# One order of stages exchanged for another on the four engines of a decoder's front

**Profiler page.** One profiled execution on the slowest core, in us unless ns is written; L12 is line 12 of the kernel. 1 busy time (PEld: TensorE's weight loads), 2 busy tenths in 40 slices (PEclk: granted clock), 3 DMA queues, 4 the chain that ended last, 5 costly groups with the idle time before them and its releaser, 6 DMA issues. The chain is left out here.

```text
span 1265.5 us, 26244 instructions; the slowest of 8 cores (1231.7 to 1265.5 us)
## 1 busy us (share of the span) xinstructions
PE 1201.2 (95%) x10962; PEld 762.0 (60%) x10962; DVE 751.9 (59%) x1539; ACT 746.7 (59%) x1733; POOL 118.5 (9%) x262
## 2 busy tenths in 40 slices
PE   6999999999999999999999999999996699999997
PEld 4576566656755665666666556656653366656663
DVE  2665777556675666765566656656656554354534
ACT  3665676566665666765666756656657353554543
POOL 2100110011011001100110110011000020102020
PEclk9987889679997988996799969878978699999999
DMA  5300000000000000000000000000000000000000
GB/s 120 124 9 7 1 3 10 7 1 3 10 7 3 10 8 1 3 10 8 1 3 9 8 3 9 8 1 1 2 1 4 1 3 4 6 4 5 2 4 5
DMA packets 21591, 13.48 MB, mean 11 GB/s; under 512 B 9312, under 2 KB 19744, under 8 KB 21472
## 3 DMA queue, kind: packets, MB, share of 16 engines
q1 hardware_dynamic: 21472, 11.80, 3.7%
HBM read 11.52 MB, written 0.26 MB: 9 GB/s over the span
## 5 line engine op out<-in xcount | busy, mean ns | idle before, releaser
L368 PE MATMUL banks<-Kbd_front,qT_front 32*128 32x512 f32 x512 | 319.3, 732 | 2.1 <-ACT V_front L410 2.1
L438 DVE TENSOR_REDUCE m_front<-banks 128x4 f32<-128x512 f32 x256 | 176.9, 691 | 190.2 <-PE banks L374 98.9
L418 ACT ACTIVATE PT_front<-banks 128x512 f32<-128x512 f32 x256 | 149.3, 591 | 79.7 <-PE banks L380 76.5
L415 ACT ACTIVATE zels_front<-zels_front 128x512 f32<-128x512 f32 x256 | 159.2, 625 | 53.0 <-DVE zels_front L440 52.3
L380 PE MATMUL banks<-ident,zels_front 128*128 128x128 f32 x1024 | 187.5, 321 | 1.1 <-ACT zels_front L415 1.0
L440 DVE TENSOR_TENSOR zels_front<-banks,m_front 128x512 f32<-128x512 f32 x256 | 177.0, 691 | 8.7
L380 PEld LDWEIGHTS banks<-ident,zels_front 128*128 128x128 f32 x1024 | 141.0, 166 | 52.6 <-issue 36.3
L605 ACT ACTIVATE rstd_front<-banks,eps 128x128 f32<-128x128 f32 x160 | 58.5, 366 | 106.7 <-PE banks L744 62.1
L368 PEld LDWEIGHTS banks<-Kbd_front,qT_front 32*128 32x128 f32 x512 | 81.8, 206 | 46.6 <-issue 27.8
L388 PE MATMUL banks<-PT_front,V_front 128*32 128x128 f32 x2048 | 78.7, 297 | 0.6
L371 PEld LDWEIGHTS banks<-causal_qk,ident_bf 32*32 32x32 bf16 x512 | 12.6, 89 | 110.0 <-issue 110.0
(11 more groups left out here) (312 smaller groups left out, 1958.0 us busy)
## 6 DMA issues: line engine op xcount, KB each, us to landing
x_front<-in_xT_dram SPq DMA_DIRECT2D x32, 64.0 KB, 2.7
ctxT_front<-in_ctxT_dram SPq DMA_DIRECT2D x32, 48.0 KB, 1.8
mask_u_front<-in_key_mask_dram SPq DMA_DIRECT2D x32, 16.0 KB, 3.1
x_all<-in_w_r_dram SPq DMA_DIRECT2D x2, 256.0 KB, 9.7
w_q<-in_w_q_dram SPq DMA_DIRECT2D x1, 512.0 KB, 6.2
w_k<-in_w_k_dram SPq DMA_DIRECT2D x1, 512.0 KB, 7.3
w_v<-in_w_v_dram SPq DMA_DIRECT2D x1, 512.0 KB, 8.1
w_o_t<-in_w_o_t_dram SPq DMA_DIRECT2D x1, 512.0 KB, 8.1
```

Of the source, the lines that this page charges most:

```text
L368: mm(out[:, :], n.qT[rows, :], n.Kbd[rows, :, :], start=True, stop=False)
L415: act.activation(n.zels[:, u, :], n.zels[:, u, :], ACT.Exp, scale=-1.0).then_inc(ph.act[s], ph.AC.step(s, f"{t}P{u}"))
L418: act.activation(n.PT[:, u, :], n.bank[u % 2][:, :], ACT.Copy).then_inc(ph.act[s], ph.AC.step(s, f"{t}PT{u}"))
L438: dve.tensor_reduce(top, scores, AX_X, ALU.min).then_inc(ph.dve[s], ph.DV.step(s, f"{t}max{u}"))
```

**Old kernel.**

- time, median of 3 runs: 1315.04 us (1268.39, 1326.93, 1315.04)
- the profiled execution: span of the slowest core (5): 1265.5 us
- spans of the eight cores in it: 1231.7 to 1265.5 us
- TensorE busy: 1201.2 us, 95%
- VectorE busy: 751.9 us, 59%
- ScalarE busy: 746.7 us, 59%
- GpSimd busy: 118.5 us, 9%
- last variance matmul of the front (L744) starts: 961.8 us

**Task.**

```
def min_gru(x, Wg, bg, Wv, bv, Wd, bd):
    g = linear(x, Wg, bg)
    v = linear(x, Wv, bv)
    d = linear(x, Wd, bd)
    x_scan = jax.nn.sigmoid(g) * jnp.tanh(v)
    a = 0.001 + 0.998 * jax.nn.sigmoid(d)
    ...
    _, h = jax.lax.associative_scan(comb, (a, x_scan), axis=1)
    return h
...
        x = x + min_gru(rmsnorm(x, w_rms_mix), Wg, bg, Wv, bv, Wd, bd)
        x = x + sliding_attn(rmsnorm(x, w_rms_attn), Wqkv, Wo)
        x = x + glu_ffn(rmsnorm(x, w_rms_ffn), Wgate, Wup, Wout)
        return x
...
    x = _layernorm(x + _L0_attn_ref(x, ...), axis=-1)
    x = _layernorm(x + _L0_xattn_ref(x, ctx_768, mask_BxS2_bf1, ...), axis=-1)
    x = _layernorm(x + _L0_ffn_ref(x, L0_ffn_w1, L0_ffn_b1, L0_ffn_w2, L0_ffn_b2), axis=-1)
```

**Change tried.** The four lists of `ORDER` are replaced. Each engine has the same stages of the same lanes in the same rounds, and for one lane they stand in the same order. Only how the lanes are interleaved differs. The three long lists are replaced from their first line to their last; of them the heads and the ends are shown, and GpSimd's new list is shown whole. Nothing else in the kernel changes.

```diff
--- before.py
+++ after.py
@@ -116,46 +116,46 @@
 
 
 ORDER = {
+    "pool": (
+        "0100112323231023010011232323102301001123232310230100112323231023010011232323102301001123232310230100"
+        "1123232310230100112323231023"
+    ),
     "pe": (
-        "0011020001301123110010123010221010233210130302213213021321031320120320321201032131013223001130011020"
-        "1210301301302210320132130123221303231232320233120032023110301231003101203110012101032210210331203132"
-        "2101320330121200331012321320203211300231123003210123120301302210320132130123221303231232320233120032"
...
+        "0101010001010121001301203110012101320210230123103312213023103010221031032312123002321313001212303021"
+        "0321120301023021302130213123212033231232320233100232032101301231001301203110012101320210230123103312"
+        "2130231030102210310323121230023213130012123030210321120301023021302130213123212033231232320233100232"
...
     ),
     "act": (
-        "0010120013010123100111230002120101323121032203313021212303212033032121020311031320011030112002011013"
-        "1032200331212123023132302232123303321002231013030210131010023011011210322010321321023133202301310220"
...
+        "0101010001100102113001023011011213022010331221230313230021031022332113230120302101201331203010212103"
+        "1030220133212102323133202322123303312002302113300102113001023011011213022010331221230313230021031022"
+        "3321132301203021012013312030102121031030220133212102323133202322123303312002302113300102113001023011"
...
     ),
     "dve": (
-        "0010100210130123121302012312320330120123103100112020311203123013202103123021332023130210230131200310"
-        "1201312030231123022103201320313100121302103101202310231230322133202133202313021023013120031012013120"
-        "3023112302210320132031310012130210310120231023123032213320213320231302102301312003101201312030231123"
...
-        "231023123032213320213320231322332323"
-    ),
-    "pool": (
-        "0100213123230123010011232233012301001123223301230100112322330123010011232233012301001123223301230100"
-        "1123223301230100112322330123"
+        "0010110010101120032312132020132031203131001120320311012032130212303221332023130223130201230131200130"
+        "1201132003231213202013203120313100112032031101203213021230322133202313022313020123013120013012011320"
+        "0323121320201320312031310011203203110120321302123032213320231302231302012301312001301201132003231213"
...
+        "321302123032213320231302231322332323"
     ),
 }
```

More of the change, by code:

```diff
@@ new lines @@
+        "0321120301023021302130213123212033231232320233100232032101301231001301203110012101320210230123103312"
+        "2130231030102210310323121230023213130012123030210321120301023021302130213123212033231232320233100232"
+        "0321013012310013012031100121013202102301231033122130231030102210310323121230023213130012123030210321"
+        "1203010230213021302131232120332312323202331002320321013012310013012031100121013202102301231033122130"
+        "2310301022103103231212300232131300121230302103211203010230213021302131232120332312323202331002320321"
@@ new lines @@
+        "0130123100130120311001210132021023012310331221302310301022103103231212300232131300121230302103211203"
+        "0102302130213021312321203323123232023310023203210130123100130120311001210132021023012310331221302310"
+        "3010221031032312123002321313001212303021032112030102302130213021312321203323123232023310023203210130"
+        "1231001301203110012101320210230123103312213023103010221031032312123002321313001212303021032112030102"
+        "3021302130213123212033231232320233100232032101301231001301203110012101320210230123103312213023103010"
@@ L132 @@
+        "220131032312123002321313001212303021032112030102302130213213123223323232322332323233"
     ),
     "act": (
-        "0010120013010123100111230002120101323121032203313021212303212033032121020311031320011030112002011013"
-        "1032200331212123023132302232123303321002231013030210131010023011011210322010321321023133202301310220"
-        "3312130231200230112103312003121021031032200331212123023132302232123303321002231013030210131010023011"
-        "0112103220103213210231332023013102203312130231200230112103312003121021031032200331212123023132302232"
@@ L138 @@
[L138 to L142, removed]
@@ L143 @@
-        "0331200312102103103220033121212302313230223212330332100223101303021013101002301101121032201032132102"
-        "3133202301310220331213023120023011210331200312102103103220033121212323323223232333223233"
+        "0101010001100102113001023011011213022010331221230313230021031022332113230120302101201331203010212103"
+        "1030220133212102323133202322123303312002302113300102113001023011011213022010331221230313230021031022"
+        "3321132301203021012013312030102121031030220133212102323133202322123303312002302113300102113001023011"
@@ new lines @@
+        "0112130220103312212303132300210310223321132301203021012013312030102121031030220133212102323133202322"
+        "1233033120023021133001021130010230110112130220103312212303132300210310223321132301203021012013312030"
+        "1021210310302201332121023231332023221233033120023021133001021130010230110112130220103312212303132300"
+        "2103102233211323012030210120133120301021210310302203312121023231332023221233033120023021133001021130"
+        "0102301101121302201033122123031323002103102233211323012030210120133120301021210310302201332121023231"
@@ L145 @@
+        "3320232212330331200230211330010211300102301101121302201033122123031323002103102233211323012030210120"
+        "1331203010212103103022013321210232313320232212330331200230211330010211300102301101121302201033122123"
+        "0313230021031022332113230120302101320131203010212103103022013321212323332232223333223233"
     ),
     "dve": (
-        "0010100210130123121302012312320330120123103100112020311203123013202103123021332023130210230131200310"
-        "1201312030231123022103201320313100121302103101202310231230322133202133202313021023013120031012013120"
@@ L159 @@
+        "2020132031203131001120320311012032130212303221332023130223130201230131200130120113200323121320201320"
+        "3120313100112032031101203213021230322133202313022313020123013120013012011320032312132020132031203131"
+        "0011203203110120321302123032213320231302231302012301312001301201132003231213202013203120313100112032"
+        "0311012032130212303221332023130223130201230131200130120113200323121320201320312031310011203203110120"
+        "321302123032213320231302231322332323"
     ),
```

**Effect.** New time over old: 1.0075, so slower.

The changed kernel is slower by 0.75%: the ratio to the kernel before is 1.0075, with a 95% interval of 1.0049 to 1.0102. In some executions of any of these kernels the cores of one half of the chip run at a lower clock, and all ratios and comparisons here leave those executions out. The medians of all 21 executions of each kernel, 1266.65 us now and 1269.38 us before, stand the other way round, so the sign of so small a difference hangs on what is left out. On 1265 us, 0.75% is 9.5 us. The median of 1315.04 us from three executions of before was high: 1315.04 and 1326.93 us are the two longest of the 21.

A forecast was written before the change was run, and what follows sets the result against it. TensorE was taken to bound the kernel to about 962 us. Idle time, start and clock summed to some -3 to +12 us on 1265.5 us; the forecast, 1300 us, range 1255 to 1332, rested on the earlier runs' band.

The forecast's parts named there:

- The number, taken from the scatter of earlier times: Whole kernel: 1300 us expected, in the same band as the kernel before, whose runs lie between 1268 and 1327 us.
- the prediction's own sum: Whole kernel: -5 to +23 us together, some -3 to +12 us with half given back, on a span of 1265.5 us.
- That TensorE bounds the front, and that the lanes keep their pairing: First input to about 962 us: TensorE bounds, busy 928.5 of 945 us; lanes stay in two pairs half a round apart.
- The order's own cost as idle time alone: TensorE idle time: rounds gain at most some 5 us or lose 5 to 15; the start loses up to 8.
- The draining window: From 872 us: it holds 8.8 of TensorE's 16.5 us of idle time, counted as idle time to be won or lost.
- The clock gives half of the loss back because the engine idles more: TensorE's clock: added idle stretches are partly given back by a higher clock, about half of 10 us lost.
- The two windows: Two 105 us windows: clock 0.92 beside 102.92 busy us, 0.80 beside 104.88, read as higher clock where TensorE idles more.
- That the slowest core follows the others: Across cores: the prediction gave no separate term for the slowest core, and set its sum on a span of 1265.5 us.
- The strongest rival: Late VectorE reductions or scan stall TensorE 4 us more in eight rounds, clock returning nothing: +32 us, 1332 us; slower 0.18.

**Why the prediction was wrong, and where it was right.**

The prediction was called no change and given as 1300 us beside a median of 1315.04 us before, which as a ratio is 1.1% faster. Measured was 0.75% slower, with an interval that leaves out 1. The time itself, 1266.65 us, lies inside the range of 1255 to 1332 us.

The main cause of the loss is the new order's own cost on TensorE, in waits and in longer busy time. With score matmuls that read all 128 rows of the array and not 32, a stand-in that held the clock at full speed, the front took 862.2 us in the new order and 838.9 in the old (mean of the eight cores, in short the mean core), 23.3 us more. Two things hid most of it: the clock gave back about 7 us, and the slowest core, which sets the time, lost less than the others.

**The number, taken from the scatter of earlier times: this step failed.** 1300 us is the middle of the band of 1268 to 1327 us in which three executions of the kernel before lay. It did not come from the prediction's own sum, which was -3 to +12 us, more loss than gain. Two of the three turned out to be the longest of 21 executions, whose median is 1269.38 us. So the number stood 15 us below the median that it is compared with, while the sum pointed the other way. The measured ratio is worth +9.5 us, inside that sum, but in part by luck, as the terms show.

**That TensorE bounds the front, and that the lanes keep their pairing: right.** TensorE is busy for 922 of 945 us after the change too. The distance was read wrongly: the second pair begins its rounds about a quarter of a round behind the first (30.2 of 116.0 us), and not half a round.

**The order's own cost as idle time alone, 5 to 15 us in the rounds and up to 8 at the start: the idle time right, the busy time left out.** At full clock the idle time of TensorE in the front grew by 10.7 us in the mean of eight cores, well inside the 5 to 23 us. The other half of the 23.3 us is busy time of the same matmuls, which the sum put at nothing. One piece of it is shown: a variance matmul behind a wait is on record with 0.49 us and without the wait with 0.39, since its weight load no longer runs beside the work ahead. The start cost 1.8 us in the first round, the second round 2.7 us, five more 2.5 us each, and the last 6.1. The cause of a part was shown: stages stand on TensorE a place too early behind a late producer. With one TensorE stage put back by one place, together with GpSimd's old list, a round went from 104.27 to 103.42 us, 0.85 of the 2.5 us. The other 1.65 us, nearly all of them busy time, stay open.

**The draining window, seen only as room for a gain: right by luck.** At full clock the last round takes 127.0 against 121.0 us, and 124.1 with the old lists in the last round alone, so the order loses there. In the measured kernels that round of the mean core became 1.1 us shorter, since it stood at half clock for 23.9 us and no longer for 39.2.

**The clock gives half of the loss back because the engine idles more: right in direction, wrong in reason.** With the real score matmuls the front of a mean core is 16.5 us longer and not 23.3, so 7 us came back, under a third. But idle time is not what raised the clock: the later rounds, which a core repeats, went from 1.3 us of idle time at a clock of 0.94 to 2.0 us at 0.90. A low clock makes TensorE look busier, since each matmul then takes longer and covers the waits: the old order's round has 0.2 us of idle time at 0.84, 1.3 at 0.94 and 2.0 at 1.00. The two windows with 0.92 beside 102.9 busy us and 0.80 beside 104.9 were read the wrong way round. What went with the falls of the clock were matmuls with 32 of 128 rows: with score matmuls of 128 rows the clock stayed at 1.00 in the rounds at 2 us of idle time in 101.8, and the kernel before went from 1264 to 1143 us. The clock's dips cost the front about 100 us in either order (939.9 - 838.9 and 956.4 - 862.2, means of the cores), far more than the change moved.

**That the slowest core follows the others: not considered, and it hid half of the loss.** The middle core lost 17.3 us in the profiled executions, the slowest nothing (1265.5 and 1264.8 us), and the ratio of times is worth 9.5 us. Before, a core came into rounds of 109.2 us at a mean clock of 0.94 or, like core 5, still had late rounds of 117 to 119 us at 0.84 to 0.87, and the slowest of eight sets the time. After, all cores repeat 116.0 us at 0.90, and their spans lie within 11 us of one another and not within 34. In more executions the slowest core lies 24.9 us above the mean core before and 6.3 us after. That this evenness makes up the difference is worked out from the spans, and no run isolated it.

**The strongest rival, 4 us more in each of eight rounds with nothing given back: not met.** A settled round is 6.9 us longer, but the whole front of the mean core only 16.5 us. The third round became 5.2 us shorter, as the order before had a bad one there (118.4 us on the mean core), and the last 1.1 us shorter.

**What to carry to other kernels.**

Take the forecast from the sum of its terms and from a base that is itself sure: here the median of three executions lay 46 us above that of 21. Where the granted clock moves, compare two orders once more with the clock held full, by a stand-in that keeps durations and waits and fills the array's rows: here it turned a blurred 0.75% into 101.8 against 104.3 us a round, sharp enough to find waits of half a microsecond. When pricing an order, count busy time as well as idle time. Read the clock column as a cause of busy time and not as its effect, and look at which matmuls use only part of the rows. Lists of stages for several engines are one object: with TensorE's list alone exchanged, both mixtures were slower than either whole order (1.034 and 1.071 times the kernel before). Judge lists by all cores, since the time is that of the slowest.

**What the runs showed of the hardware that was not expected.**

Score matmuls with 32 of 128 rows and those with 128 rows have the same columns, but the kernel with the second kind is 10% faster (0.904 of the kernel before, 0.902 to 0.907), nearly all by the clock: 194 us at half clock in the front (mean of the cores) went to none, which is worth 97 of the 101 us that the front lost. By the Trainium skill's "TensorE: Matmul & The Clock Gate", Part 1, activity opens the gate; here the clock went with the rows in use and not with busy time, which was 97% or more of the settled rounds at either clock.

The clock's dips repeat with the program. In the profiled executions of the kernels before and after a core comes, after some rounds, into one that is repeated to 0.1 us (109.2, 109.2, 109.2 us; 116.0, 116.0, 116.0 us), dips included, and the same order can settle in more than one.
